# Quantised feed-forward stage of a decoder: all products on VectorE, up values rounded on ScalarE, TensorE fed identity products ahead of its last matmuls

## The diff under test

- GpSimd computes nothing in this stage any more; VectorE makes all eight products, as one instruction that subtracts a constant and multiplies.
- The sigmoid is rounded by one VectorE instruction, which adds 192 and takes the minimum; the product takes the 192 off again. Before, two instructions scaled, added, took the minimum and subtracted.
- The up values are rounded wholly on ScalarE, in two passes for each chunk. For the product of gate and up, chunk 0 is scaled by VectorE and the others by ScalarE.
- VectorE's orders of maxima, roundings and products are new.
- ScalarE's table of the sigmoid is loaded at the start of the stage, and the one of the logarithm ahead of the fifth scale.
- TensorE computes ten identity products once three chunks are multiplied, and eight more behind the one that spreads the last maxima. Their results are not used.
- Chunk 0 is rounded in two halves of tokens by VectorE, and the last matmuls wait for each half.

The diff (lines taken away from VectorE's program are left out; they stand in the kernel above):

```diff
...
 SIG = 65536.0
+GRID = 192.0
...
         block = ctx.enter_context(nc.Block())
         NP = NJ * NC
-        POOL_PRODUCTS = 3
         ON_DVE = (1, 1, 1, 3)
-        ORDER = (3, 2, 0, 1)
+        AHEAD = 4
         def absmax(eng, out, in_):
             return eng.tensor_reduce(out, in_, AX.XY if len(in_.shape) > 2 else AX.X, ALU.max, apply_absolute_value=True)
...
         @block.gpsimd
         def _(pool):
             m.stages.zero_spent(pool)
-            for c in range(POOL_PRODUCTS):
-                pool.wait_ge(s["g_int"], c + 1)
-                pool.wait_ge(s["sig_int"], c + 1)
-                nc.gpsimd.tensor_tensor(m.G[:, c, :, :], m.S[:, c, :, :], m.G[:, c, :, :], ALU.mult).then_inc(s["product"], 1)
-            for n, c in enumerate(ORDER[0:2]):
-                pool.wait_ge(s["pool_int"], n + 1)
-                nc.gpsimd.tensor_tensor(m.G[:, c, :, :], m.G[:, c, :, :], m.U[:, c, :, :], ALU.mult).then_inc(s["pool_product"], 1)
         @block.tensor
         def _(pe):
...
                 pe.wait_ge(s["col_ready"], k + 1)
                 nc.tensor.matmul(psM[:, 0:P], m.q_col[:, 0:1].broadcast_to([P, P]), m.ident, start=True,
                                  stop=True).then_inc(s["all_psum"], 1)
+            def keep_awake(n):
+                for _ in range(n):
+                    nc.tensor.matmul(m.bank[6][:, 0:P], m.ident, m.ident, start=True, stop=True)
             for c in range(NC):
                 for t in range(CT):
...
                                  stop=True).then_inc(s["gu_psum"], 1)
                 if n == NP + 1:
                     spread_maxima(1)
-            for k in range(2, 5):
-                spread_maxima(k)
+            spread_maxima(2)
+            spread_maxima(3)
+            pe.wait_ge(s["gu_copied"], 2 * NP)
+            pe.wait_ge(s["multiplied"], NC - 1)
+            keep_awake(10)
+            spread_maxima(4)
+            keep_awake(8)
             for c in range(NC):
-                pe.wait_ge(s["o_ready"] if c < NC - 1 else s["o_last"], c + 1 if c < NC - 1 else 1)
                 for t in range(CT):
+                    if c == 0:
+                        pe.wait_ge(s["o_ready"], 1 + t // 2)
+                    else:
+                        pe.wait_ge(s["o_ready"], c + 2)
                     for j in range(NJ):
                         mm = nc.tensor.matmul(m.bank[c][:, t * D:(t + 1) * D], m.G[:, c, j, t * P:(t + 1) * P], w.down[:, j, :],
                                               start=(j == 0), stop=(j == NJ - 1))
...
                 dst = (m.G if n < NP else m.U)[:, n % NC, n % NP // NC, :]
                 nc.scalar.activation(dst, m.bank[4 + n % 3][:, :], ACT.Copy).then_inc(s["gu_copied"], 1)
+            def shift_gate(c):
+                shift(m.G[:, c, :, :], m.G[:, c, :, :], m.q_k[:, 1:2]).then_inc(s["g_shifted"], 1)
             def sigmoid(c):
                 act.wait_ge(s["g_int"], c + 1)
                 nc.scalar.activation(m.S[:, c, :, :], m.G[:, c, :, :], ACT.Sigmoid, scale=m.q_s[:, 1:2]).then_inc(s["sig_ready"], 1)
+            def up_integers(c):
+                shift(m.U[:, c, :, :], m.U[:, c, :, :], m.q_k[:, 2:3]).then_inc(s["u_shifted"], 1)
+                act.wait_ge(s["u_shifted"], c + 1)
+                nc.scalar.activation(m.U[:, c, :, :], m.U[:, c, :, :], ACT.Identity, bias=-MAGIC).then_inc(s["u_int"], 1)
             def apply(c):
...
                     op = nc.scalar.activation(x, x, ACT.Identity, bias=m.offset16[:, c, t:t + 1], scale=m.rstd16[:, c, t:t + 1])
                 op.then_inc(s["act_x_new"], 1)
+            act.preload_act_table_set("sigmoid_and_others")
             act.wait_ge(s["wT_psum"], 1)
             for n in range(3):
                 nc.scalar.activation(m.qwT[:, 3 * n:3 * n + 3, :].rearrange("p n o -> p (n o)"), m.bank[4 + n][:, 0:3 * P],
...
             for c in range(NC):
                 act.wait_ge(s["xT_psum"], c + 1)
                 shift(m.xq[:, c, :], m.bank[c][:, :], m.q_k[:, 0:1]).then_inc(s["x_shifted"], 1)
-            for n in range(NP + 4):
+            for n in range(NP + AHEAD):
                 copy_piece(n)
             act.wait_ge(s["scaled"], 2)
+            up = iter(range(NP + AHEAD, 2 * NP))
+            shift_gate(0)
+            copy_piece(next(up)), copy_piece(next(up))
+            shift_gate(1)
+            copy_piece(next(up)), copy_piece(next(up))
+            sigmoid(0)
+            copy_piece(next(up)), copy_piece(next(up))
+            shift_gate(2)
+            sigmoid(1)
+            copy_piece(next(up)), copy_piece(next(up))
+            shift_gate(3)
+            sigmoid(2)
+            sigmoid(3)
+            act.wait_ge(s["scaled"], 3)
             for c in range(NC):
-                shift(m.G[:, c, :, :], m.G[:, c, :, :], m.q_k[:, 1:2]).then_inc(s["g_shifted"], 1)
-                for n in range(NP + 4 + 2 * c, NP + 6 + 2 * c):
-                    copy_piece(n)
-                if c > 0:
-                    sigmoid(c - 1)
-            sigmoid(NC - 1)
-            act.wait_ge(s["scaled"], 3)
-            for c in ORDER:
-                shift(m.U[:, c, :, :], m.U[:, c, :, :], m.q_k[:, 2:3]).then_inc(s["u_shifted"], 1)
+                up_integers(c)
             act.wait_ge(s["scaled"], 4)
-            for c in ORDER:
+            for c in range(1, NC):
                 shift(m.G[:, c, :, :], m.G[:, c, :, :], m.q_k[:, 3:4]).then_inc(s["q_shifted"], 1)
+            act.preload_act_table_set("natural_log_exp_and_others")
             act.wait_ge(s["scaled"], 5)
-            for c in range(NC - 1):
+            for c in range(1, NC):
                 shift(m.G[:, c, :, :], m.G[:, c, :, :], m.q_k[:, 4:5]).then_inc(s["o_shifted"], 1)
-            act.preload_act_table_set("natural_log_exp_and_others")
             for c in range(NC):
                 if c > 0:
                     apply(c - 1)
...
             v = nc.vector
             link = Chain(dve, s["step"]).link
...
+            def column(parts):
                 v.tensor_reduce(m.q_col[:, 0:1], parts, AX.X, ALU.max).then_inc(s["col_ready"], 1)
...
+            def scale(k, unit):
                 dve.wait_ge(s["all_psum"], k + 1)
                 link(v.tensor_reduce(m.q_t[:, 0:1], psM[:, 0:P], AX.X, ALU.max))
                 if unit is None:
...
                 dve.wait_ge(s["g_shifted"], c + 1)
                 v.tensor_scalar(m.G[:, c, :, :], m.G[:, c, :, :], MAGIC, None, ALU.subtract).then_inc(s["g_int"], 1)
...
+            def round_sigmoid(c):
                 dve.wait_ge(s["sig_ready"], c + 1)
...
+                link(v.tensor_scalar(m.S[:, c, :, :], m.S[:, c, :, :], GRID, GRID + 1.0 - 1.0 / SIG, ALU.add, ALU.min))
+            def gate_product(c):
+                link(v.scalar_tensor_tensor(out=m.G[:, c, :, :], in0=m.S[:, c, :, :], scalar=GRID, in1=m.G[:, c, :, :],
+                                            op0=ALU.subtract, op1=ALU.mult))
+            def product_max(c):
+                return absmax(v, m.q_parts[:, c:c + 1], m.G[:, c, :, :])
+            def up_piece(n):
+                return piece_max(NP + n)
             link(absmax(v, m.q_parts[:, 0:1], m.X[:, :, :]))
...
+            column(m.q_parts[:, 0:1])
+            scale(0, None)
             unit_of(0, m.q_s[:, 0:1], 1.0)
             for c in range(NC):
                 dve.wait_ge(s["x_shifted"], c + 1)
...
             for n in range(NP):
                 op = piece_max(n)
             link(op)
...
+            column(m.q_parts[:, 0:NP])
+            scale(1, 0)
+            up_piece(0), up_piece(1)
+            gate_integers(0)
+            up_piece(2), up_piece(3)
+            gate_integers(1)
+            up_piece(4), up_piece(5), up_piece(6), up_piece(7)
+            round_sigmoid(0)
+            gate_product(0)
+            up_piece(8), up_piece(9)
+            gate_integers(2)
+            unit_of(1, m.q_s[:, 1:2], 1.0)
+            product_max(0)
+            up_piece(10)
+            link(up_piece(11))
+            column(m.q_parts[:, NP:2 * NP])
+            gate_integers(3)
+            scale(2, 0)
+            round_sigmoid(1)
+            gate_product(1)
+            product_max(1)
+            round_sigmoid(2)
+            gate_product(2)
+            product_max(2)
+            round_sigmoid(3)
+            gate_product(3)
+            link(product_max(3))
+            column(m.q_parts[:, 0:NC])
+            scale(3, 1)
+            unit_of(2, m.q_s[:, 3:4], m.q_s[:, 2:3])
+            link(v.tensor_scalar(m.G[:, 0, :, :], m.G[:, 0, :, :], m.q_k[:, 3:4], MAGIC, ALU.mult, ALU.add))
             for c in range(NC):
...
+                if c > 0:
+                    dve.wait_ge(s["q_shifted"], c)
+                dve.wait_ge(s["u_int"], c + 1)
+                v.scalar_tensor_tensor(out=m.G[:, c, :, :], in0=m.G[:, c, :, :], scalar=MAGIC, in1=m.U[:, c, :, :],
+                                       op0=ALU.subtract, op1=ALU.mult).then_inc(s["multiplied"], 1)
```

(46 more changed lines are left out.)

## The program it belongs to

```python
def _L1_ffn_ref(x, w_gate, w_up, w_down):      # w_gate, w_up (384, 128), w_down (128, 384)
    def act_qdq(x):                            # one scale for the whole tensor
        qmax = 2.0 ** 15 - 1.0
        scale = jnp.maximum(jnp.max(jnp.abs(x)) / qmax, 1e-12)
        return jnp.clip(jnp.round(x / scale), -qmax - 1.0, qmax) * scale
    def fixed_qdq_u16(x):
        scale = 1.0 / 65536.0
        return jnp.clip(jnp.round(x / scale), 0.0, 65535.0) * scale
    x = act_qdq(x)
    up = act_qdq(x @ lpbq_dequant(w_up).T)
    gate = act_qdq(x @ lpbq_dequant(w_gate).T)
    sig = fixed_qdq_u16(jax.nn.sigmoid(gate))
    gate = act_qdq(gate * sig)
    o = act_qdq(gate * up)
    return o @ lpbq_dequant(w_down).T
x = _layernorm(x + _L1_ffn_ref(x, L1_ffn_w_gate, L1_ffn_w_up, L1_ffn_w_down), axis=-1)
```

## Where the time went without the edit

| stretch of the profiled execution, us | what it holds | VectorE busy | ScalarE busy | GpSimd busy | granted clock of TensorE |
|---|---|---|---|---|---|
| 545 to 558 | gate matmuls, copies and maxima, second scale | 9.66 | 8.94 | 0.00 | 1.00 |
| 558 to 568 | gate integers, first sigmoid, up matmuls | 5.39 | 9.71 | 0.00 | 0.98 |
| 568 to 584 | sigmoid roundings, up maxima, third scale | 15.57 | 8.05 | 8.08 | 0.50 |
| 584 to 598 | gate products and maxima, fourth scale | 13.66 | 6.06 | 3.43 | 0.50 |
| 598 to 611 | products of gate and up | 12.78 | 5.89 | 8.14 | 0.50 |
| 611 to 624 | last maxima, fifth scale | 11.44 | 2.37 | 0.00 | 0.50 |
| 624 to 637.5 | last matmuls, sums and norms | 9.46 | 7.11 | 0.00 | 0.82 |
| 637.5 to 644 | last norms and stores | 3.17 | 2.24 | 0.00 | 0.89 |

### Its profile

How to read it: one execution, slowest core, us unless ns; L and a number is a source line. 1 busy time by engine, 2 the same in 40 slices (tenths; PEclk the granted TensorE clock), 3 DMA queues, 4 the chain that set the end, 5 groups by cost and what they waited for, 6 DMA issues and landing times. The chain is left out here.

```text
span 644.0 us, 16922 instructions
## 1 busy us (share of the span) xinstructions
PE 513.8 (80%) x5909; PEld 411.1 (64%) x5909; DVE 442.0 (69%) x1092; ACT 321.2 (50%) x808; POOL 210.3 (33%) x267
## 2 busy tenths in 40 slices
PE   3899977899998795999799999968999996920025
PEld 2777766687877553666588888856888874310025
DVE  3488883578877569445555565555888885689986
ACT  2688881456556331333244545523655564773333
POOL 2465653334433123655400000013454430024500
PEclk9999995799999689999979999976999997965559
DMA  4530000000000000000000000000000000000002
GB/s 125 170 105 17 12 8 13 18 27 25 17 20 2 2 0 2 0 2 1 0 15 14 14 8 21 0 14 18 26 22 20 20 2 2 0 1 0 0 0 66
DMA packets 17857, 13.33 MB, mean 21 GB/s; under 512 B 1618, under 2 KB 17042, under 8 KB 17812
## 3 DMA queue, kind: packets, MB, share of 16 engines
q1 hardware_dynamic: 17812, 12.74, 6.6%
HBM read 8.01 MB, written 1.05 MB: 14 GB/s over the span
## 5 line engine op out<-in xcount | busy, mean ns | idle before, releaser
L1208 POOL TENSOR_TENSOR e_hid<-e_gated,e_relu 128x512 f32<-128x512 f32 x32 | 40.6, 1268 | 52.9 <-DVE e_gated L1323 52.7
L1084 PEld LDWEIGHTS bank<-body_sb,e_hid 128*128 128x128 f32 x288 | 37.5, 195 | 21.5 <-issue 13.6
L530 DVE TENSOR_REDUCE rowmax<-bank 128x8 f32<-128x512 f32 x64 | 43.8, 685 | 9.3 <-PE bank L353 9.3
L1185 ACT ACTIVATE e_relu<-bank 128x512 f32<-128x512 f32 x36 | 21.5, 597 | 54.2 <-PE bank L1062 45.7
L139 POOL TENSOR_TENSOR xb<-X,made_bias 128x128 f32<-128x128 f32 x32 | 14.5, 454 | 103.2 <-DVE r L149 92.6
L1323 DVE TENSOR_TENSOR e_gated<-e_relu,bank 128x512 f32<-128x512 f32 x32 | 21.9, 686 | 32.5 <-PE bank L1072 28.1
L1391 PE MATMUL bank<-head_sb,q_col 128*128 128x128 f32 x10 | 3.3, 421 | 47.6 <-DVE q_col L1488 47.6
L1084 PE MATMUL bank<-body_sb,e_hid 128*128 128x128 f32 x288 | 38.9, 280 | 2.4 <-DVE r L1295 1.8
L1062 PE MATMUL bank<-e_xTc,body_sb 128*128 128x512 f32 x72 | 39.3, 628 | 0.0
L353 PEld LDWEIGHTS bank<-a_mov,a_stat 64*128 64x128 f32 x512 | 38.3, 210 | 1.1
L353 PE MATMUL bank<-a_mov,a_stat 64*128 64x128 f32 x512 | 38.1, 294 | 0.0
(11 more groups left out here) (253 smaller groups left out, 1487.4 us busy)
## 6 DMA issues: line engine op xcount, KB each, us to landing
xs<-X SPq DMA_DIRECT2D x56, 64.0 KB, 1.8
body_sb<-in_body SPq DMA_DIRECT2D x3, 954.0 KB, 5.0
kvT<-in_ctxT SPq DMA_DIRECT2D x32, 64.0 KB, 1.9
out<-X SPq DMA_DIRECT2D x4, 256.0 KB, 2.3
body_sb<-in_body SPq DMA_DIRECT2D x1, 953.5 KB, 4.9
X<-in_x SPq DMA_DIRECT2D x1, 896.0 KB, 7.4
mid_sb<-in_mid SPq DMA_DIRECT2D x1, 448.0 KB, 3.6
head_sb<-in_head SPq DMA_DIRECT2D x1, 422.0 KB, 3.5
```

What stands on the lines that cost most here:

```text
L530: nc.vector.tensor_reduce(m.rowmax[:, r, :], psS[r][:, :].rearrange("p (x k) -> p x k", k=T), AX.X, ALU.max).then_inc(s[f"max_done{r}"].se ...
L1084: mm = nc.tensor.matmul(psY[:, t * D:(t + 1) * D], m.hid[:, n % DEEP, t * P:(t + 1) * P], w2, start=(j == 0 and t == 0), stop=(j == MM - 1 ...
L1208: nc.gpsimd.tensor_tensor(m.hid[:, n % DEEP, :], a, m.relu[:, n % DEEP, :], ALU.mult).then_inc(s["hid_ready"], 1)
```

## Measured

Change in run time: -2.4%.

The kernel after the change took 630.34 us (median of 4 runs, 629.83 to 632.04), against 645.4 us before on the same chip. The ratio is 0.9762, with a 95% interval of 0.9725 to 0.9799. The profiled execution took 630.45 us; its trace spans 628.6 us.

What follows compares the result with a forecast made beforehand. VectorE was taken to bound the stage from the second scale on; 12.8 us from its new order plus 3.1 us at TensorE's last matmuls made 15.9 us saved, so 630.0 us, between 627.0 and 633.5.

Steps and rivals of the forecast that it cites:

- its mechanism: VectorE passes stretch while GpSimd multiplies: the same product took 4.97 us beside a GpSimd product and 1.75 us alone.
- TensorE's end: Last 48 matmuls after the fifth scale: started in halves and with the clock warm, they end 3.6 us sooner.
- The sum for VectorE: VectorE's new order summed from the second scale (557.6): last maximum at about 607 against 619.8, 12.8 us earlier.
- ScalarE just in time: ScalarE's eight up passes of 1.57 us each end near 589, just in time.
- the deducted half microsecond: Taken off TensorE's 3.6 us: eight identity products at half clock would last 3.4 us, with 1.9 us free.
- VectorE's own order for what holds the end after the fifth scale: After the fifth scale, the last block ends 3.6 us sooner, held then by VectorE's order.
- The rival that would have ended slower: VectorE's stretching is not GpSimd's doing; eight products at 4.97 us add 26 us, giving 656 us; chance of slower 0.015.

## Review

### Why the prediction was right

The forecast was 630.0 us with 627.0 to 633.5; 630.34 us was measured. Its terms hold one by one, and its mechanism stands the test. That the total came within 0.4 us is partly luck: the changed part became 16.33 us shorter in the traces where 15.9 were forecast, the time ahead of it was 0.93 us longer in the kernel after, and the kernel before took 645.4 us beside it, not the 645.94 from which the forecast subtracts.

**The main cause.** VectorE bounds the stage from the maxima of the gate to the last maxima, and this stretch became 12.83 us shorter; the other 3.50 us came at TensorE's end behind it. The largest single item in VectorE's stretch is waiting for GpSimd. VectorE's pass over 1,536 elements (a maximum excepted) and GpSimd's product over the same size do not run side by side in these traces: the one that comes second waits until the other has ended. In the kernel before, five VectorE passes waited so, 11.6 us together: a pass of 0.95 us took up to 4.20 and a product of 1.75 us took 4.97, and each ended 0.8 or 1.6 us behind the end of a GpSimd product. With five GpSimd products on tiles of their own added to the new kernel, with nothing waiting for them, it took 643.22 instead of 630.34 us: 12.9 us more, with VectorE passes that were 13.7 us longer in the trace. That is the price of five such products put on top, not the worth of moving them. The Trainium skill describes such a lock in SBUF — State Buffer, section Who interferes with whom: the two engines share a pair of ports; for a VectorE instruction in a 2-port mode, whoever issues first has the pair for the whole instruction and the other blocks fully; one with two inputs in SBUF contends with a GpSimd instruction that reads SBUF; a tensor_reduce never contends. The traces here agree: waits of up to 3.2 us, and maxima at 1.75 us beside a GpSimd product. Which mode the plain passes ran in they do not show.

**The cause alone is worth about 4 to 5 us, since the products have to be paid.** With the five products moved to VectorE in the old kernel (each maximum of the product of gate and up directly behind its product, all else as it was), it took 641.45 beside 646.4 us: 11.6 us of waits gone, 6.9 us of work added. The rest of the gain came from fewer passes on VectorE and from TensorE's end. One pass instead of two for each rounded sigmoid is worth 4.0 us, the up roundings on ScalarE 4.2 us, the identity products 2.6 us and the early table load 0.6 us, each read from the stretch between two columns of maxima (or from the last one to the end) that grew in the trace when this part alone was undone. These parts were undone one at a time, so their sum (11.4 us, against 12.3 us between the kernel with the products moved and the one after) is no proof that nothing else counts, and stretch by stretch the two do not agree. Between the maxima of the product of gate and sigmoid and the last ones, the kernel after is only 1.8 us shorter than the one with the products moved (17.31 against 19.10), though undoing the up roundings there cost 4.2 us: in the older order one of the four roundings ran while VectorE waited for a scale, and VectorE had not yet the scaling of chunk 0 (1.02 us). So the 4.2 us are the price of putting the four passes in front of the four products. The new order of maxima and the halves of chunk 0 were not tried alone.

**The sum for VectorE.** The forecast went from the second scale, at 557.6: the up maxima 16.9 us behind it, those of the product of gate and sigmoid at 590 and the last ones at about 607, 12.8 us earlier than before. The scale was ready at 558.5, the up maxima followed 16.7 us behind it, and the other two came at 590.6 and 607.9; from the gate's column on, the stretch was 12.83 us shorter. Counting the passes in their new order with lengths from the old trace worked because VectorE was nearly never idle there (busy for 15.05 of 15.41 us between the up maxima and those of the product of gate and sigmoid), and because the long passes were set aside as waits and not taken as the price of a product. Adding up busy times of the old profile would have counted the waits as work.

**ScalarE just in time.** Its eight passes over the up values were to end near 589; they ended at 589.8, 4.2 us before VectorE's first use of them.

**TensorE's end.** The last stretch, from the column of the last maxima to the end of the kernel, was to shrink by 3.6 less 0.5 us for identity products that might run at half clock. It shrank by 3.50 us (24.18 to 20.68): the last 48 products took 2.2 us less and started 1.3 us sooner behind the column. In the traced execution the clock rose at about 606, inside the first block of ten identity products, so the second block of eight took 1.95 us and held nothing up: the deducted half microsecond was not paid. That rests on the clock and not on the code: in three other kernels with the same two blocks (no early table load, the sigmoid in two passes, the up roundings on VectorE) the second block ran mostly or wholly at half clock, took 3.4 to 3.6 us, and that stretch was 0.7 to 1.0 us longer.

**What the forecast had wrong in detail.** It took VectorE's own order for what holds the end after the fifth scale. VectorE did take up the first quarter of the last products late, at 614.92, but it waited 0.32 and 0.41 us for TensorE ahead of the third and the fourth. Both engines are about even there, and TensorE is the later one. With all identity products left out the stretch was 2.6 us longer, so TensorE's pace does reach the end.

**The rival that would have ended slower** (VectorE's passes stay long with GpSimd idle, 656 us) is refuted by the traces: with GpSimd idle all eight products took 1.75 to 1.76 us.

### What to carry to other kernels

Where VectorE bounds a stage, look in the timeline for passes of one shape with different lengths, and for what GpSimd does in the long ones: work given to GpSimd can cost VectorE more than doing it (here 11.6 us of waits for 6.9 us of saved work). Then count the bounding engine's passes with their lengths alone, and move or fuse those; maxima may stay beside GpSimd. Filler matmuls, whose results nobody uses, can help in front of the last block (2.6 us here, but 1.6 to 1.9 us in the kernels whose second filler ran at half clock), so a filler behind which real work queues should be short enough to fit the free time even at half clock.

### What the runs showed of the hardware

- The exclusion between VectorE and GpSimd goes both ways: a GpSimd product took 3.43 us when VectorE ran only a maximum and small operations beside it, and 4.01 to 4.08 us when it came up behind a VectorE pass. In the run with GpSimd busy on its own the two engines alternated, three GpSimd products taking 12.48 us.
- The moment at which TensorE's clock rises is not fixed by the code. After 11 to 17 us without work, the same ten identity products saw it rise from 0.50 to 1.00 about 3.1 us after their start in two traces (the kernel after, and the one with GpSimd busy), 3.4 us after it in a third (up roundings on VectorE), and not at all within 4.6 us in two others (no early table load, two-pass sigmoid). In the three traces without identity products it rose 4.7 to 5.6 us after the start of the last matmuls. It can also fall behind them: with the up roundings on VectorE it stood at 1.00 through an idle 2.3 us and was back at 0.50 while TensorE was at work again. The Trainium skill, TensorE: Matmul & The Clock Gate, Part 1, calls the number of slow matmuls at a start run-variable for one kernel. The traces here are of different kernels, one execution each, and among them it varied too.
- A VectorE pass over half of a chunk (768 elements, three runs of 256) took 0.69 us where the whole chunk of 1,536 takes 0.96, and with the scale 0.73 to 0.75 against 1.02 us. Two halves are 0.4 to 0.5 us dearer than the whole. What sets this was not tried.
- The time ahead of the changed stage differed by up to 4.2 us between traces, also of kernels with the same code there (column of gate maxima at 554.8 to 559.0 us). Changes of 1 to 3 us were therefore read from stretches of the traces, not from medians. Where this spread comes from stays open.
